# One kernel on one core: the second layer's attention is planned one gather period later

**Profile.** One profiled execution on the slowest core, in us unless ns is written; L12 is line 12 of the kernel. 1 busy time (PEld: TensorE's weight loads), 2 busy tenths in 40 slices (PEclk: granted clock), 3 DMA queues, 4 the chain that ended last, 5 costly groups with the idle time before them and its releaser, 6 DMA issues. The chain is left out here.

```text
span 1535.5 us, 21638 instructions
## 1 busy us (share of the span) xinstructions
PE 1245.7 (81%) x6688; PEld 694.9 (45%) x6688; DVE 952.2 (62%) x2613; ACT 616.4 (40%) x1293; POOL 548.1 (36%) x574
## 2 busy tenths in 40 slices
PE   5999879879899888899989887698777887778731
PEld 2433333323333333334334355477556676666620
DVE  4548547647668658668558445070838678494794
ACT  2423223213223223224132245486466566565721
POOL 0000610620430520621603404403665464653555
PEclk9999889879999989999999888698898899789965
DMA  9922102102002102102139258664545556455431
GB/s 297 332 114 83 43 13 83 38 18 83 32 25 82 37 18 82 43 26 72 45 105 285 76 166 235 163 212 149 167 146 178 164 177 196 125 184 177 148 108 57
DMA packets 155818, 183.63 MB, mean 120 GB/s; under 512 B 16621, under 2 KB 104237, under 8 KB 155078
## 3 DMA queue, kind: packets, MB, share of 16 engines
q1 hardware_dynamic: 139334, 148.83, 30.2%
q0 software_dynamic: 16384, 33.59, 7.8%
HBM read 83.79 MB, written 98.57 MB: 119 GB/s over the span
## 5 line engine op out<-in xcount | busy, mean ns | idle before, releaser
L1176 POOL DMA_INDIRECT y<-y_rows,idxy x256 | 268.0, 1047 | 269.9 <-DMA y_rows<-ys 116.2
L1140 POOL DMA_INDIRECT rows<-xn,idx x256 | 248.8, 972 | 86.1 <-issue 84.2
L1012 ACT ACTIVATE hs<-GY 128x512 f32<-128x512 f32 x176 | 105.0, 597 | 360.6 <-PE GY L767 284.3
L767 PE MATMUL GY<-xn0T,wff 128*128 128x512 f32 x352 | 196.5, 641 | 0.7 <-issue 0.7
L783 PE MATMUL ACC<-hs,wff 128*128 128x512 f32 x352 | 192.2, 635 | 0.4 <-issue 0.4
L1114 POOL TENSOR_TENSOR rs<-rs,neg_half 128x4 f32<-128x4 f32 x16 | 16.4, 1025 | 328.1 <-DVE rs L1214 328.1
L817 PE MATMUL U<-ident,xg 128*128 128x128 f32 x576 | 102.7, 306 | 33.1 <-ACT xT L1028 21.9
L1527 DVE TENSOR_TENSOR hs<-hs,B 128x512 f32<-128x512 f32 x96 | 65.6, 684 | 98.3 <-PE B L773 36.6
L1527 DVE TENSOR_TENSOR hs<-hs,U 128x512 f32<-128x512 f32 x80 | 54.9, 686 | 102.5 <-ACT hs L1012 67.3
L1321 DVE TENSOR_TENSOR att<-X,causal 128x512 f32<-128x512 f32 x128 | 82.8, 684 | 39.8 <-PE X L678 15.7
L1121 POOL TENSOR_TENSOR ppause<-neg_half 128x1 f32<-128x1 f32 x32 | 6.4, 198 | 280.7 <-DVE idx L1470 231.3
(11 more groups left out here) (262 smaller groups left out, 2185.0 us busy)
## 6 DMA issues: line engine op xcount, KB each, us to landing
xg<-rows SPq DMA_DIRECT2D x144, 256.0 KB
y_rows<-ys SPq DMA_DIRECT2D x144, 256.0 KB
rows<-zero SPq DMA_DIRECT2D x2, 12288.0 KB, 45.9
rows<-zero SPq DMA_DIRECT2D x6, 2048.0 KB, 9.5
wd<-in_wd SPq DMA_DIRECT2D x1, 5120.0 KB, 24.0
wff<-in_w SPq DMA_DIRECT2D x3, 1408.0 KB, 9.2
rows<-xn,idx POOLq DMA_INDIRECT x256
y<-y_rows,idxy POOLq DMA_INDIRECT x256
```

Of the source, the lines that this page charges most:

```text
L767: nc.tensor.matmul(G[u % 2][:, :], w1_0[:, u * P:(u + 1) * P], xn0T[:], start=True, stop=True).then_inc(sem["g_ps"], 1)
L1012: nc.scalar.activation(hs[:, u % RH, :], G[u % 2][:, :], ACT.Silu).then_inc(sem["silu_ready"], 1)
L1140: pool.indirect_dma_start(rows, bass.IndirectOffsetOnAxis(ap=idx[:, t * 8 + k:t * 8 + k + 1], axis=0), xn1[:, t, :], None)\
L1176: pool.indirect_dma_start(y8[:, i % RG, k, :], None, y_d[0:groups * Q * P, :], bass.IndirectOffsetOnAxis(ap=idxy[:, b, t * 8 + k:t * 8 + k ...
```

**Old kernel.**

| | before |
|---|---|
| median of 3 runs | 1532.39 us (1522.57 to 1544.94) |
| the profiled execution | 1537.33 us, span 1535.5 us |
| PE / DVE / ACT / POOL busy | 1245.7 / 952.2 / 616.4 / 548.1 us |
| groups 1100 to 1200 us: PE, DVE, ACT, POOL busy | 78.29, 67.83, 62.48, 57.86 us |
| groups 1200 to 1300 us: PE, DVE, ACT, POOL busy | 80.76, 71.32, 62.36, 55.27 us |
| 1450 to 1500 us: the same | 21.38, 41.89, 17.34, 28.53 us |
| 1500 us to the end | 5.78, 14.72, 3.55, 18.25 us |

**Reference program.**

```python
xn = _layernorm(x)
# attention, 16 heads of 8, mixed per token
xr = _rms(xn, g1)
Q, K, V = (einsum(xr, W).reshape(b, s, H, HD) for W in (Wq, Wk, Wv))
Q1, Q2 = split(elu(Q), 2); K1, K2 = split(elu(K), 2)
kv1 = einsum('bshe,bshd->bsed', K1, V) * SCALE
kv2 = einsum('bshe,bshd->bsed', K2, V) * SCALE
attn = einsum('bshe,bsed->bshd', Q1, kv1) - lmb * einsum('bshe,bsed->bshd', Q2, kv2)
attn = (1.0 - LAMBDA_INIT) * _rms(attn, g2)
attn = _rms(attn, g3) + attn
s = einsum(gelu(einsum(attn, W1)), W2) + attn
# experts: 8 of 160 for each token, and one shared
routed = sum of the 8 chosen of w_down @ silu(w_gate @ xn), weighted
shared = silu(xn @ w_gate_shared.T) @ w_down_shared.T
out = x + s * silu(routed + shared)
```

**Modification.** The attention of each batch is planned a period later. qkv of batch 0 moves from slots 29 to 32 to slots 50 to 53; qkv of batch b+1 stands in period b (before: b+2), exp at the start of the batch's own period, mix and rms in the batch's own period (before: in the one ahead), and a_T, up, down and s1 in the next period (before: in its own). In period 6 these belong to batch 5, and s1 and finish now stand ahead of the period's first weigh. In period 7 now stand exp, mix, rms, a_T, up, down and s1 of batch 7 and the attention steps of batch 6.

```diff
--- before.py
+++ after.py
@@ -168,7 +168,6 @@
     "xsh_loaded", "sg_ps", "sg_ready", "sh_ps", "gath0", "gath1", "gath2", "gath3", "y8_used", "acc_ready", "g_ready",
     "x1f_loaded", "out_ready", "out_stored", "mix_link")
 
-LEAD = 1
 ENDS = ((0, T // 2), (T // 2, T - 1), (T - 1, T))
 GATHER0 = FIRST_PAGES // Q
 GSTEP = MORE_PAGES // Q
@@ -210,52 +209,42 @@
     AFTER.setdefault(slot, []).extend(items)
 
 
-def front(b, slot):
-
-    for t in range(T):
-        plan(slot + t, ("qkv", b, t), ("elu", b, t))
-    plan(slot + T - 1, ("exp", b, 0))
-
-
-def tail(b, slot):
+def attention(b, slot):
 
     for i, name in enumerate(("a_T", "up", "down")):
         plan(slot + i, (name, b, 0))
-
-
-front(0, 29)
-plan(33, ("mix", 0, 0), ("mix", 0, 2), ("rms", 0, 0))
-front(1, 44)
-for b in range(NB):
+    plan(slot + 3, ("s1", b, 0))
+    plan(slot + 3, ("finish", b, 0))
+
+
+for t in range(T):
+    plan(GATHER0 + 2 + t, ("qkv", 0, t), ("elu", 0, t))
+for b in range(NB - 1):
     base = BASE[b]
-    c = b + LEAD
-    more = c < NB
-    w0, w1, w2, w3 = (4, 7, 10, 14) if b < NB - 1 else (4, 5, 6, 8)
-    tail(b, base + 1)
+    plan(base + 2, ("exp", b, 0))
+    if b:
+        attention(b - 1, base + 1)
     plan(base + 2, ("shared_up", b, 0))
     plan(base + 3, ("shared_down", b, 0))
-    plan(base + w0, ("weigh", b, 0))
-    if b:
-        plan(base + w0, ("finish", b - 1, 0))
-    plan(base + w0, ("s1", b, 0))
-    if more:
-        plan(base + w0, ("mix", c, 0))
-    plan(base + w1, ("weigh", b, 1))
-    if more:
-        plan(base + w1, ("mix", c, 2))
-    plan(base + w2, ("weigh", b, 2))
-    if more:
-        plan(base + w2, ("rms", c, 0))
-    if c + 1 < NB:
-        for t in range(T):
-            plan(base + w2 + t // 2, ("qkv", c + 1, t), ("elu", c + 1, t))
-        plan(base + w2 + 1, ("exp", c + 1, 0))
-    plan(base + w3, ("weigh", b, 3))
-    if b < NB - 1:
-        plan(base + w3, ("end", b, 0))
-plan(PERIOD7 + 5, ("end", NB - 1, 0))
-plan(PERIOD7 + 6, ("end", NB - 1, 1), ("finish", NB - 1, 0))
-plan(PERIOD7 + 8, ("end", NB - 1, 2), ("finish", NB - 1, 1), ("finish", NB - 1, 2))
+    plan(base + 4, ("weigh", b, 0), ("mix", b, 0))
+    plan(base + 7, ("weigh", b, 1), ("mix", b, 2))
+    plan(base + 10, ("weigh", b, 2), ("rms", b, 0))
+    for t in range(T):
+        plan(base + 10 + t // 2, ("qkv", b + 1, t), ("elu", b + 1, t))
+    plan(base + 14, ("weigh", b, 3), ("end", b, 0))
+LAST = NB - 1
+plan(PERIOD7 + 2, ("exp", LAST, 0))
+attention(LAST - 1, PERIOD7 + 1)
+plan(PERIOD7 + 2, ("shared_up", LAST, 0))
+plan(PERIOD7 + 3, ("shared_down", LAST, 0))
+plan(PERIOD7 + 4, ("mix", LAST, 0), ("weigh", LAST, 0))
+plan(PERIOD7 + 5, ("mix", LAST, 2), ("weigh", LAST, 1))
+plan(PERIOD7 + 6, ("rms", LAST, 0))
+for i, name in enumerate(("a_T", "up", "down")):
+    plan(PERIOD7 + 7 + i, (name, LAST, 0))
+plan(PERIOD7 + 8, ("weigh", LAST, 2))
+plan(PERIOD7 + 10, ("s1", LAST, 0), ("end", LAST, 0), ("finish", LAST, 0), ("end", LAST, 1), ("finish", LAST, 1))
+plan(PERIOD7 + 11, ("weigh", LAST, 3), ("end", LAST, 2), ("finish", LAST, 2))
 
 
 def kind(name, t):
```

**Predicted.** PE and its hand-overs with ScalarE bound the groups, batch 7's gathers the before-kernel's end. VectorE's queue there adds 33.5 us, about 4 and another 4 come back: net +25.5, 1558 us, range 1544 to 1571.

**Effect.** Slower: a run takes 1.4% more time than it did.

The changed kernel took 1557.84 us, median of 10 runs (1544.42 to 1564.25); the kernel before, in 10 runs on the same chip, 1539.25 us. The ratio is 1.0138, 95% interval 1.0086 to 1.0190: some 19 to 21 us slower, less than 2%. The profiled execution of the changed kernel was its longest (1567.2 us, span 1565.4 us); slots 0 to 28, whose program is the same in both kernels, took 5.8 us more in it.

What follows compares the result with a forecast made beforehand.

Steps and rivals of the forecast that it cites:

- the forecast rise of 25.5 us: Whole kernel: +33.5 us behind the last group, less about 4 and another 4 us given back earlier.
- The forecast of that stretch, +33.5 us: Behind the last groups, from s1 in period 6: VectorE runs batch 7's chain behind batch 6's, ending near 1569, +33.5 us.
- batch 6's a1b 4.5 us later relative to s1: Period 6: finish and first weigh now stand behind s1, so batch 6's a1b is written at 1497.6 instead of 1493.1.
- 11.7 us from that a1b to s1: Batch 6 after its a1b: up and down go through PE and ScalarE, so s1 comes 11.7 us later, at 1509.3.
- first half of mix 10.8: Period 7, batch 7, after s1 and finish of 2.1 us: first half of mix takes VectorE 10.8 us.
- weigh, second half and weigh 15.7: Period 7, batch 7: weigh, second half of mix and weigh take 15.7 us, so rms starts at 1537.9.
- 20.6 us from rms to the last s1: Period 7, batch 7: 20.6 us from rms to s1, taken from 1484.2 to 1504.8, putting s1 at 1558.5.
- The forecast of the way back, 8 us: Ahead of the end: 4 us from one output chain less with groups, another 4 or so from first groups and ScalarE.
- one output chain less beside the groups: Phase with groups: one output chain fewer, down matmuls alone 1.9 us a batch, estimated 4 us for all three steps.
- the first 48 groups: They lose two qkv, elu and exp sets; with exp, gelu and silu together on ScalarE, another 4 us or so.
- A term that the forecast held at nothing: slots 136 to 140: Period 6, up to s1 of slot 140: claimed that s1 stays at about 1457, no change.
- The strongest other side: Groups give nothing back and the whole 33.5 us stays: 1566 us; slower by over 2% had chance 0.40.

**Why the prediction was right.**

The forecast was 1558 us, 1.7% slower, range 1544 to 1571; measured were 1557.84 us and 1.4% (interval 0.9 to 1.9%). The direction and the main mechanism held. The hit on the microsecond is partly luck: the forecast rise of 25.5 us stood on a median of 1532.39 us, ten runs of the kernel before gave 1539.25, and the rise was 18.6 us. Both of its terms missed by some 4 to 6 us, and both towards a rise too large.

**Main cause: VectorE's queue behind the last groups.** The change puts mix and rms of batch 6 and then of batch 7 behind the s1 that comes with the groups' last slots (slot 140). VectorE works them off in order and becomes the last, in place of the gathers, as was forecast. From that s1 to the end it took 106.7 to 107.7 us in four traces with the changed order and the whole mix, against 77.5 to 78.3 in three in which batch 6's mix and rms stood ahead of it: 29 us. With the mix of batch 7 left out, 20.1 us of VectorE's work, the stretch fell to 87.4 us. With batch 7's chain alone moved into the last period, and batch 6's left where it was, it stayed at 77.5 us and the whole kernel at a ratio of 0.9985. So the loss is not that a chain stands in the last period, but that two stand in a row: mix of batch 7 then starts 54 us behind s1 and not 20.

**The forecast of that stretch, +33.5 us, was 5 too large.** Its terms were: batch 6's a1b 4.5 us later relative to s1 (measured 40.6 us from s1 to the start of that write, 35.9 before: 4.7), 11.7 us from that a1b to s1 (11.2), first half of mix 10.8 (10.7), weigh, second half and weigh 15.7 (1523.27 to 1538.90: 15.6), and 20.6 us from rms to the last s1. This last one was the step that missed: it took 16.2 us (1538.90 to 1555.10). In the kernel before, the shared expert's projection and the output's silu stood in the way between a1b and s1, as the timeline of that kernel shows:

```profile
1493.85 1.11 PE L893 MATMUL X<-ident,a1b 128*128 128x128 f32 x4 [18.22 <-DVE a1b L1682]
...
1497.63 0.63 ACT L1086 ACTIVATE og<-og 128x512 f32<-128x512 f32 x1 [21.36 <-DVE og L1705]
1498.16 0.58 ACT L1073 ACTIVATE a1T<-X 128x512 f32<-128x512 f32 x1
...
1500.80 1.97 PE L911 MATMUL V<-xsh,wgs 128*64 128x512 f32 x2
1500.90 0.60 ACT L1077 ACTIVATE a1T<-X 128x512 f32<-128x512 f32 x1 [0.86 <-issue]
...
1502.70 2.00 PE L904 MATMUL X<-wf,a1T 128*128 128x128 f32 x8
```

The first copy of a1T stood behind the silu of og, which waited for VectorE, and started 4.3 us behind the transposes (1493.85). The gelu into a1T was done at 1501.50, but the down matmul started at 1502.70, behind the 2 us of the shared projection. In the changed kernel these steps of batch 7 are long done:

```profile
1549.51 0.60 ACT L1062 ACTIVATE a1T<-X 128x512 f32<-128x512 f32 x1 [38.45 <-PE X L882]
...
1552.92 2.07 PE L893 MATMUL X<-wf,a1T 128*128 128x128 f32 x8 [0.69 <-ACT a1T L1066]
```

The copy starts 1.2 us behind the transposes (1548.36), and s1 comes 7.5 us behind the start of a1b's write, not 11.7. A duration was carried over together with its neighbours, which don't move with it.

**The forecast of the way back, 8 us, was some 4 to 6 too small.** It gave 4 us to one output chain less beside the groups, and 4 to the first 48 groups, which lose the projections, elu and exp of batches 0 and 1 (the early projections), together with exp standing beside gelu on ScalarE. Slots 28 to 53 alone took 80.3, 77.3, 81.0 and 72.2 us with the early projections and 62.7, 67.9, 65.0 and 68.2 without, means of 77.7 and 66.0: 11.8 us. The 72.2 us are from the kernel before with exp beside gelu, in which one of the two exps is out of this stretch; without that trace the difference is 13.6 us. The 81.0 us are those of the changed kernel with nothing but the early part put back, and its ratio was 1.0235 (1.0116 to 1.0353) against 1.0103 on another chip, intervals that overlap. The relief is larger than TensorE's own (busy 66.1 to 69.8 us with the projections, 60.8 to 62.7 without): with all of the early work ScalarE was busy 59.6 to 59.7 us of the stretch and TensorE idled 11.4, 6.1 and 10.0 us for it, with one exp out 56.2 and 3.3 us, without the early projections 48.0 to 48.4 us and 0.4, 2.6, 0 and 5.2 us. That the load on ScalarE is the reason fits these figures, but the waits overlap (3.3 and 5.2 us), and no run tested it by itself. The output chain's 4 us can't be found: slots 53 to 136 took 361 to 379 us in three traces with the order of before and 345 to 386 in three with the changed order and exp beside gelu, a scatter larger than the term.

**A term that the forecast held at nothing: slots 136 to 140.** From slot 136 to the s1 in slot 140 it took 22.8 to 25.8 us in the five traces with an exp in slot 138 and 17.2, 19.8 and 18.9 in the three without, means of 23.8 and 18.6: 5 us. The sum let this s1 stay where it was. TensorE's new wait for a1b there, 5.7 and 5.9 us in the two traces of the changed kernel, since VectorE takes 40.6 us and not 36.0 from s1 to a1b, isn't needed for the longer slots: with only the exps moved in the kernel before there is no such wait, and the stretch still took 23.7 us. With the exps of the changed kernel put back behind elu there was no wait either, and it took 18.9 us. What an exp costs in these slots it may give back in those that it left; that lies in the scatter of slots 53 to 136.

ScalarE also loads its tables 59 times, not 66: 9.0 us of its time. With only the exps moved in the kernel before, the ratio was 0.9990 (0.9941 to 1.0039), so at most 9 us of it can lie on the path.

**The balance.** 29 us at the end and 5 ahead of it, less 12 to 14 in the first groups, are 20 to 22 us. Measured are 21.2 us by the ratio on one chip and 15.4 on the other (18.6 and 10.1 between the medians). The stages give the sign and the size, no more: in six traces the way from the start of the kernel to slot 28, whose program never changed, scatters over 15 us, and slots 53 to 136 over more. The strongest other side, that the groups give nothing back (1566 us, 2.2% slower), did not come to pass, but the upper end of the interval, 1.9%, was not far from it.

**What to carry to other kernels.**

Moving a stage one period later in a software pipeline takes it from the start and hangs it on the end. At the end, count which engine's queue is longest from the last event that the main loop still sets, with all chains of the drain in their order; here one chain fitted under the gathers and left the end at 77.5 us, and two in a row made it 29 us longer. And when an interval of a trace is used for another place, take out of it what other steps put there: an output chain of 11.7 us was one of 7.5 as soon as nothing stood beside it.

**What the runs showed of the hardware.**

A switch of ScalarE's table took 1.3 us where ScalarE had no other wait. The timeline of ScalarE in the changed kernel with exp behind elu:

```profile
1203.99 0.47 ACT L1053 ACTIVATE v<-X,r1all 128x128 f32<-128x128 f32 x1
1204.48 1.28 ACT L1058 ACT_TABLE_LOAD   x1
1205.78 1.06 ACT L1058 ACTIVATE neg<-neg 128x1024 f32<-128x1024 f32 x1
1206.74 0.58 ACT L1017 ACTIVATE xT<-U 128x512 f32<-128x512 f32 x1
1207.34 1.28 ACT L1026 ACT_TABLE_LOAD   x1
```

The step behind ends at 1204.46, the load takes 1.28 us, and exp starts at 1205.78: 1.32 us for the switch. Of the 65 switches in the trace of the kernel before 46 took at most 1.33 us, the median 1.31. The Trainium skill, page "ScalarE: Activation LUTs", section "What ACT_TABLE_LOAD costs", gives about 1283 ns for the load and about 1380 ns more for a drain, 2.66 us a switch. The load's own time agrees with these traces (1283 ns); the drain does not show in such a switch, and the measurement decides. By the page's 2.66 us the seven loads saved would be worth 18.6 us, an estimate; the kernel before with only the exps moved, which saves them, had a ratio of 0.9990, and the lower end of its interval is a gain of 9 us.
